# Low parts of x for graphs 2 to 7 on VectorE instead of GpSimd, with new instruction orders and PSUM banks, in a graph attention and self-attention kernel

### Which function is being tuned?

```python
def _gat_heads(x, adj, W, a):
    Wh = jnp.einsum('bnf,hfo->bhno', x, W)
    f1 = jnp.einsum('bhno,ho->bhn', Wh, a[:, :O])
    f2 = jnp.einsum('bhno,ho->bhn', Wh, a[:, O:])
    e = f1[:, :, :, None] + f2[:, :, None, :]
    e = jnp.where(e > 0, e, LEAKY_ALPHA * e)
    e = jnp.where(adj[None, None] > 0, e, NEG_INF)
    attn = jax.nn.softmax(e, axis=-1)
    return jnp.einsum('bhnm,bhmo->bhno', attn, Wh)
...
    h = jax.nn.elu(_gat_heads(enc_inputs, adj, W_heads, a_heads))
    h = jnp.transpose(h, (0, 2, 1, 3)).reshape(B, N, -1)
    out = _gat_heads(h, adj, W_out[None], a_out[None])[:, 0]
    out = jax.nn.elu(out)
    ffn = jnp.maximum(out @ w1 + b1, 0.0) @ w2 + b2
    y = ffn + out
    return (y - mu) / jnp.sqrt(var + LN_EPS) * ln_gamma + ln_beta
...
    q = split_heads(h @ Wq.T + bq)
    k = split_heads(h @ Wk.T + bk)
    v = split_heads(h @ Wv.T + bv)
    scores = jnp.einsum('bhqd,bhkd->bhqk', q, k) * scale
    scores = jnp.where(mask, -jnp.inf, scores)
    attn = jax.nn.softmax(scores, axis=-1)
    out = jnp.einsum('bhqk,bhkd->bhqd', attn, v)
    return out @ Wo.T + bo
...
    x = _layernorm(x + _L0_gnn_ref(x, ...))
    x = _layernorm(x + _L1_gnn_ref(x, ...))
```

### What was edited?

The low parts of x for graphs 2 to 7 move from GpSimd to VectorE, with one semaphore for all eight instead of two. All other operations stay as they are, in number, size and engine. The order of steps is new on all four engines, and nearly all PSUM banks are assigned anew. The diff is cut to the early steps, some late ones and the code.

```diff
     "tensor": [
-        ("features0", (1, 3, 5, 19, 24, 26, 36, 80)),
-        ("spread_a", (2, 4, 6, 8)),
-        ("features1", (7, 9, 10, 11, 22, 46, 49, 58)),
-        ("features2", (12, 13, 15, 17, 27, 31, 34, 56)),
-        ("scores1", (14, 16, 18, 20, 37, 40, 44, 62)),
-        ("project_bv", (23,)),
-        ("attend3", (148, 158, 164, 174, 180, 190, 194, 196)),
-        ("out_projection", (155, 170, 173, 182, 186, 193, 197, 198)),
+        ("features0", (1, 2, 5, 11, 20, 24, 44, 61)),
+        ("spread_a", (3, 4, 6, 9)),
+        ("features1", (7, 8, 10, 12, 21, 35, 39, 67)),
+        ("features2", (13, 14, 16, 18, 22, 27, 37, 38)),
+        ("scores1", (15, 17, 19, 26, 34, 36, 47, 56)),
+        ("project_bv", (108,)),
+        ("attend3", (147, 155, 163, 174, 184, 186, 194, 196)),
+        ("out_projection", (159, 171, 175, 182, 188, 190, 197, 198)),
...
     "vector": [
-        ("x_lo", (0, 3)),
+        ("x_lo", (0, 2, 3, 5, 14, 19, 27, 28)),
-        ("w_lo0", (2,)),
-        ("w_lo1", (4,)),
-        ("fold_heads", (5, 6, 7, 8)),
-        ("fold_split", (9,)),
-        ("bias_bo", (17,)),
-        ("elu1a", (23, 26, 35, 49, 54, 66, 88, 95)),
+        ("w_lo0", (4,)),
+        ("w_lo1", (6,)),
+        ("fold_heads", (7, 8, 9, 10)),
+        ("fold_split", (11,)),
+        ("elu1a", (25, 32, 41, 52, 62, 72, 77, 95)),
+        ("bias_bo", (138,)),
...
     "scalar": [
-        ("x_hi", (0, 1, 3, 4, 16, 27, 29, 50)),
-        ("w_hi", (2, 5, 6)),
-        ("wh_out0", (7, 8, 11, 25, 40, 46, 58, 96)),
+        ("x_hi", (0, 2, 3, 4, 18, 20, 29, 40)),
+        ("w_hi", (1, 5, 7)),
+        ("wh_out0", (6, 10, 12, 13, 35, 46, 78, 81)),
...
     "gpsimd": [
-        ("x_lo_rest", (0, 1, 4, 6, 9, 17)),
-        ("w_lo2", (2,)),
-        ("wout_sum", (3,)),
-        ("wo_lo", (5, 7, 8, 11)),
-        ("em_loa", (12, 16, 19, 22, 26, 30, 37, 38)),
-        ("x_beta", (13, 15, 21, 24, 25, 34, 36, 58)),
+        ("w_lo2", (0,)),
+        ("wout_sum", (1,)),
+        ("x_beta", (2, 5, 18, 24, 27, 37, 39, 52)),
+        ("wo_lo", (3, 4, 6, 8)),
+        ("em_loa", (7, 11, 13, 16, 20, 23, 29, 33)),
...
 BANKS = {
-    "as": (1, 3, 0, 2),
-    "wh0": (0, 2, 4, 3, 5, 3, 5, 0),
-    "wh1": (1, 5, 1, 0, 1, 3, 0, 3),
-    "wh2": (1, 2, 1, 2, 4, 7, 1, 7),
+    "as": (2, 0, 4, 0),
+    "wh0": (0, 1, 3, 2, 3, 4, 1, 0),
+    "wh1": (5, 2, 5, 1, 1, 7, 4, 6),
+    "wh2": (0, 2, 0, 2, 0, 2, 5, 0),
...
@@ -197,7 +196,6 @@
 }
 
 WARM = 18
-FIRST_X = 2
 PLAIN = 2
 
 
@@ -376,7 +374,7 @@
             sem(n) for n in ("a_spread_mm", "folded_split", "second_scores_folded", "bv_projected_mm"))
         s_attnhi, s_attnlo, s_bqs, s_gatb2, s_x1bo = (
             sem(n) for n in ("attention_hi_ready", "attention_weights_ready", "bq_scaled", "gat_b2_ready", "x1_bo_ready"))
-        s_xhi, s_xlo, s_xlo_rest = sem("xt_hi_ready"), sem("xt_lo_ready"), sem("xt_lo_rest_ready")
+        s_xhi, s_xlo = sem("xt_hi_ready"), sem("xt_lo_ready")
         s_whmm = [sem(f"wh{c}_mm") for c in range(CH)]
         s_s1, s_mask1, s_nm1, s_e1, s_r1, s_p1, s_p1tmm = (
             sem(n) for n in ("s1_mm", "masked1", "minus_m1_ready", "e1_ready", "r1_ready", "p1_ready", "p1t_mm"))
@@ -492,7 +490,7 @@
                         last = mm(dst[:, 0:CW], xt[:, g, k, :], w_in[:, k, 0:CW], start=(k == 0), stop=(k == KT - 1))
                     last.then_inc(s_whmm[0], 1)
                     return
-                pe.wait_ge(*((s_xlo, g + 1) if g < FIRST_X else (s_xlo_rest, g - FIRST_X + 1)))
+                pe.wait_ge(s_xlo, g + 1)
                 wait_once(pe, s_wlo[c], 1)
                 if c == CH - 1:
                     wait_once(pe, s_fold, 2)
@@ -816,7 +814,7 @@
 
             def k_out(p):
                 act.wait_ge(s_kmm, p + 1)
-                wait_once(act, s_xlo_rest, GRAPHS - FIRST_X)
+                wait_once(act, s_xlo, GRAPHS)
                 wait(act, s_sc, 8 * (p - R_QK + 1))
                 for t in range(KT):
                     last = activation(kt[p % R_QK][:, t, :, :], pair_tile("k", p)[:, t, :, :], ACT.Identity,
@@ -1169,13 +1167,6 @@
         def _(pool):
             P = nc.gpsimd
 
-            def x_low(i):
-                g = FIRST_X + i
-                pool.wait_ge(s_xhi, g + 1)
-                b = g % R_XT
-                P.tensor_tensor(xt_lo[b][:, :, :], xt[:, g, :, :], xt_hi[b][:, :, :].bitcast(fp32),
-                                ALU.subtract).then_inc(s_xlo_rest, 1)
-
             def w_low(c):
                 pool.wait_ge(s_whi[c], 1)
                 P.tensor_tensor(w_lo[:, :, chunk(c)], w_in[:, :, chunk(c)], w_hi[:, :, chunk(c)].bitcast(fp32),
@@ -1242,7 +1233,7 @@
             pool.wait_ge(s_ones, 2)
             run("gpsimd", {
                 "spread_r3": spread_r3,
-                "x_lo_rest": x_low, "w_lo2": lambda _: w_low(2), "attn_lo": attn_lo, "wout_sum": sum_w_out,
+                "w_lo2": lambda _: w_low(2), "attn_lo": attn_lo, "wout_sum": sum_w_out,
                 "em_loa": lambda g: em_low(g, 0), "em_lob": lambda g: em_low(g, 1), "wo_lo": w_out_low, "x_beta": x_beta, "gat_b2": gat_plus_b2, "x1_bo": x1_plus_bo,
                 "inverse_std0": lambda g: inverse_std(0, g),
                 "inverse_std1": lambda g: inverse_std(1, g), "inverse_std2": lambda g: inverse_std(2, g),
```

More of the change, by code:

```diff
@@ L12 @@
         ("warm", (0,)),
-        ("features0", (1, 3, 5, 19, 24, 26, 36, 80)),
-        ("spread_a", (2, 4, 6, 8)),
[3 rows of a table removed]
-        ("colsum", (21,)),
-        ("project_bv", (23,)),
[3 rows of a table removed]
-        ("features_out_a", (39, 43, 55, 64, 75, 87, 95, 100)),
-        ("features_out_b", (41, 48, 60, 71, 77, 91, 102, 105)),
[3 rows of a table removed]
[L28 to L31, removed]
@@ L32 @@
-        ("queries", (118, 136, 150, 166)),
-        ("keys", (121, 134, 153, 167)),
[6 rows of a table removed]
-        ("out_projection", (155, 170, 173, 182, 186, 193, 197, 198)),
+        ("features0", (1, 2, 5, 11, 20, 24, 44, 61)),
+        ("spread_a", (3, 4, 6, 9)),
[3 rows of a table added]
+        ("colsum", (23,)),
[3 rows of a table added]
+        ("features_out_a", (40, 46, 53, 62, 75, 82, 93, 99)),
+        ("features_out_b", (43, 48, 57, 71, 80, 88, 97, 102)),
[3 rows of a table added]
+        ("transpose_gat", (69, 83, 90, 101, 107, 120, 123, 131)),
+        ("ffn_up", (72, 87, 98, 110, 113, 125, 128, 135)),
@@ L41 @@
+        ("ffn_down", (78, 91, 105, 114, 117, 132, 134, 140)),
+        ("transpose_x1", (104, 109, 127, 133, 145, 148, 157, 161)),
+        ("project_bv", (108,)),
+        ("queries", (116, 137, 152, 166)),
+        ("keys", (119, 136, 151, 169)),
[6 rows of a table added]
+        ("out_projection", (159, 171, 175, 182, 188, 190, 197, 198)),
     ],
     "vector": [
-        ("x_lo", (0, 3)),
+        ("x_lo", (0, 2, 3, 5, 14, 19, 27, 28)),
         ("a_split", (1,)),
-        ("w_lo0", (2,)),
-        ("w_lo1", (4,)),
@@ L47 @@
-        ("fold_heads", (5, 6, 7, 8)),
-        ("fold_split", (9,)),
-        ("masks", (10,)),
[3 rows of a table removed]
-        ("bias_bo", (17,)),
-        ("attn_hi", (20, 34, 50)),
-        ("elu1a", (23, 26, 35, 49, 54, 66, 88, 95)),
[L56 to L59, removed]
[21 rows of a table removed]
-        ("at_norm", (208, 222, 232, 238, 249, 263, 270, 272)),
[4 rows of a table removed]
-        ("final_norm", (254, 258, 261, 269, 274, 285, 286, 287)),
+        ("w_lo0", (4,)),
@@ L87 @@
+        ("w_lo1", (6,)),
+        ("fold_heads", (7, 8, 9, 10)),
+        ("fold_split", (11,)),
+        ("masks", (12,)),
+        ("masks_late", (13,)),
[5 rows of a table added]
+        ("attn_hi", (30, 36, 65)),
+        ("wo_out", (39, 46, 55, 71, 84, 97, 113, 123)),
+        ("wo_fold", (42, 48, 59, 76, 85, 103, 118, 131)),
[16 rows of a table added]
+        ("bias_bo", (138,)),
[5 rows of a table added]
+        ("at_norm", (209, 226, 240, 246, 263, 267, 278, 279)),
[4 rows of a table added]
+        ("final_norm", (245, 259, 269, 275, 276, 291, 292, 293)),
     ],
     "scalar": [
-        ("x_hi", (0, 1, 3, 4, 16, 27, 29, 50)),
@@ L90 @@
-        ("w_hi", (2, 5, 6)),
-        ("wh_out0", (7, 8, 11, 25, 40, 46, 58, 96)),
-        ("wh_out1", (9, 10, 12, 17, 37, 65, 72, 95)),
-        ("wo_hi", (13, 14, 30, 38)),
[3 rows of a table removed]
[L97 to L111, removed]
[4 rows of a table removed]
-        ("rb_out", (152, 164, 172, 178, 185, 191, 198, 199)),
+        ("x_hi", (0, 2, 3, 4, 18, 20, 29, 40)),
@@ new lines @@
+        ("w_hi", (1, 5, 7)),
+        ("wh_out0", (6, 10, 12, 13, 35, 46, 78, 81)),
+        ("wh_out1", (8, 9, 11, 19, 38, 45, 62, 89)),
+        ("wo_hi", (14, 15, 16, 44)),
[3 rows of a table added]
+        ("colsum_out", (30,)),
+        ("p1t_out", (31, 34, 43, 60, 65, 76, 88, 100)),
+        ("exp_ha", (37, 47, 55, 68, 69, 86, 92, 105)),
+        ("exp_hb", (39, 49, 54, 67, 74, 85, 97, 109)),
+        ("em_hia", (42, 53, 59, 70, 82, 96, 101, 111)),
```

(34 more changed lines are left out.)

### What did one profiled run look like?

The page is one execution under the profiler, slowest core; times in us unless marked ns, Lnnn a source line. Parts: engine busy times, 40 slices in busy tenths (PEclk is TensorE's granted clock), DMA queues, the critical chain, the costliest instruction groups (busy, mean ns, idle before and its releaser), DMA issues.

```text
span 163.5 us, 4870 instructions; the slowest of 8 cores (161.4 to 163.5 us)
## 1 busy us (share of the span) xinstructions
PE 151.1 (92%) x1224; PEld 131.8 (81%) x1224; DVE 128.3 (78%) x386; ACT 124.2 (76%) x426; POOL 75.8 (46%) x93
## 2 busy tenths in 40 slices
PE   5997999999999999999999989999999799999960
PEld 2445998999999989989998978988988679789640
DVE  1459409767789795979899899899989989598693
ACT  4244599999999999794856336559999999999900
POOL 0043491676853086772769643266331122253413
PEclk9998699999999999999999999999999999999998
DMA  4899993000000000000000000000000000001112
GB/s 62 229 309 329 289 301 129 0 0 4 2 0 4 2 0 2 6 0 0 4 2 0 0 6 0 2 4 0 0 6 2 0 4 2 6 0 36 66 64 98
DMA packets 4210, 8.05 MB, mean 49 GB/s; under 512 B 468, under 2 KB 2772, under 8 KB 3928
## 3 DMA queue, kind: packets, MB, share of 16 engines
q1 hardware_dynamic: 4128, 7.74, 15.6%
q10 hardware_dynamic: 56, 0.01, 0.0%
HBM read 6.70 MB, written 1.05 MB: 47 GB/s over the span
## 4 chain that ended last, share of the span: by engine, by line
PE 65%; issue 11%; DVE 9%; ACT 6%; DMA 4%; SPq 1%; DVEq 1%; POOLq 0%; POOL 0%; ACTq 0%
PE psum L533 6%; PE psum L578 5%; PE psum L503 5%; DMA e_all<-w_heads 4%; PE psum L504 4%; PE psum L657 4%; PE psum L505 4%; PE psum L586 3%; PE psum L648 3%; PE psum L685 3%; PE psum L544 3%; PE psum L514 2%; PE psum L545 2%; PE psum L546 2%; ACT e_all L848 2%
## 5 line engine op out<-in xcount | busy, mean ns | idle before, releaser
L1194 POOL TENSOR_TENSOR em_lo<-em_all,em_hi 128x512 fp32r<-128x512 f32 x16 | 21.7, 1360 | 15.7 <-ACT em_hi L763 15.7
L1240 POOL TENSOR_TENSOR rstd<-ve,neg_half 128x1 f32<-128x1 f32 x24 | 14.6, 610 | 28.6 <-DVE ve L1056 28.6
L848 ACT ACTIVATE e_all<-e_all,nb 128x128 f32<-128x128 f32 x64 | 24.9, 402 | 0.0
L544 PE MATMUL psum<-wout_hi,em_lo 128*128 128x256 f32 x64 | 19.7, 307 | 0.1
L545 PE MATMUL psum<-wout_lo,em_hi 128*128 128x256 f32 x64 | 18.0, 282 | 0.0
L546 PE MATMUL psum<-wout_hi,em_hi 128*128 128x256 f32 x64 | 18.0, 282 | 0.0
L721 ACT ACTIVATE wh<-psum,one 128x344 f32<-128x344 f32 (+1 forms) x24 | 13.6, 602 | 5.4 <-PE psum L505 5.2
L533 PE MATMUL psum<-p1t,wh 128*128 128x128 f32 x128 | 16.8, 278 | 0.5 <-DVE em_all L1012 0.3
L503 PE MATMUL psum<-w_hi,xt_lo 128*128 128x344 f32 x44 | 16.4, 374 | 0.3 <-DVE p3t_all L947 0.2
L533 PEld LDWEIGHTS psum<-p1t,wh 128*128 128x128 f32 x128 | 15.4, 191 | 1.4 <-issue 1.3
L504 PE MATMUL psum<-w_lo,xt_hi 128*128 128x344 f32 x44 | 14.7, 334 | 0.0
(11 more groups left out here) (150 smaller groups left out, 478.8 us busy)
## 6 DMA issues: line engine op xcount, KB each, us to landing
x_all<-w_out SPq DMA_DIRECT2D x1, 1024.0 KB, 10.8
xn<-x SPq DMA_DIRECT2D x1, 1024.0 KB, 15.2
out<-fin SPq DMA_DIRECT2D x8, 128.0 KB, 1.7
ffn_w<-w_ffn SPq DMA_DIRECT2D x1, 768.0 KB, 11.5
tail<-w_attn SPq DMA_DIRECT2D x3, 256.0 KB, 14.3
e_all<-w_heads SPq DMA_DIRECT2D x2, 344.0 KB, 6.2
xt<-x_t SPq DMA_DIRECT2D x1, 512.0 KB, 7.8
e_all<-w_heads SPq DMA_DIRECT2D x1, 336.0 KB, 7.9
```

What stands on the lines that cost most here:

```text
L544: mm(dst, lo, wout_hi[:, t, :], start=(t == 0), stop=False)
L848: last = activation(e3[g % R_E3][:, i, :], e3[g % R_E3][:, i, :], ACT.Exp, bias=nb3[g][:, i:i + 1], accum_out=sum3[g][:, head:head + 1])
L1194: P.tensor_tensor(em_lo[g % R_EL][:, part, :], em[g % R_EM][:, part, :], em_hi[g % R_EL][:, part, :].bitcast(fp32), ALU.subtract).then_inc ...
L1240: P.tensor_tensor(rstd[i][g][:, :], ve[i][g][:, :], neg_half[:, :], ALU.pow).then_inc(s_rstd[i], 1)
```

### How long did it take before?

| | before |
| --- | --- |
| median of 3 runs | 165.27 us (164.23 to 167.06) |
| the profiled execution's own time | 165.0 us |
| its span, slowest core (all cores) | 163.5 us (161.4 to 163.5) |
| TensorE matmuls busy | 151.1 us, 92% of the span |
| VectorE busy | 128.3 us, 78% |
| ScalarE busy | 124.2 us, 76% |
| GpSimd busy | 75.8 us, 46% |
| mean granted TensorE clock, this core (all cores) | 0.986 (0.986 to 0.997) |

### What was predicted before the run?

TensorE was taken to bound the kernel, its matmuls busy for 133.5 of 137 us between 20 and 157 us. The terms gave 165.3 - 1.2 - 0.5 - 0.3 = 163.3 us; the prediction was 163.4 us, range 160.8 to 166.4 us.

### Did it help?

Change in run time: +1.4%.

| | before | after |
|---|---|---|
| median us (runs) | 164.88 (164.23 to 167.06) | 167.21 (166.59 to 170.15) |
| profiled execution, us | 165.0 | 167.26 |
| its span, us (slowest core) | 163.5 (core 0) | 165.5 (core 7) |
| spans of the eight cores, us | 161.4 to 163.5 | 163.0 to 165.5 |

After over before is 1.0135, with a 95% interval of 1.0084 to 1.0185. The kernel is about 2.2 us slower; 163.4 us and a small gain were forecast. Every ratio and interval in this document leaves out executions in which the cores of one die ran longer at a lower granted clock.

What follows compares the result with a forecast made beforehand.

Steps and rivals of the forecast that it cites:

- The gain of 1.2 us at the start: Start, TensorE: the third attention-vector broadcast gets a bank already free, so its 1.19 us wait for ScalarE goes; about 1.2 us.
- The half microsecond from the clock: Around 16 us: a denser start saves part of at most 1.9 us lost to the lower clock, say 0.5 us.
- The net gain of 0.3 us in the middle: Long middle of TensorE's work: new gaps and closed gaps about cancel, at a net gain of 0.3 us.
- the move alone is worth about nothing: About 4.9 us leaves GpSimd, 3 to 4 us joins VectorE, mostly before 40 us; by itself worth close to nothing.
- the end hardly changes: End: last attention and projection steps keep their TensorE places; the 7 us with 0.92 us busy stay.
- The way to the other side: Attention stage: VectorE, with 3 to 4 us more work, runs late and holds TensorE by 3 us, giving 167 us.

### Why was the prediction wrong?

**What the outcome came from.** The new orders of VectorE and GpSimd put long GpSimd subtractions beside VectorE instructions whose results TensorE is about to need, and both engines then take longer. This is the main cause. The kernel went from 164.9 to 167.2 us, a ratio of 1.0135. The kernel before has such stretched instructions too, up to 1.78 us in place of 0.69, with 0 to 1.1 us of waiting behind it, and VectorE's busy time rose by little more than the six added subtractions (128.3 to 131.0 us, of which 2.5 are theirs). So the loss is in where they lie, not in how many there are. There are two new places, each worth about 1 us.

- The one that picks out the slowest core lies near 30 us. GpSimd waits for x to land and then subtracts twice to make the low parts of the weights of the second round of attention. On a core where x lands by 28.5 us, these lie beside VectorE's masking and normalising, which go from 0.69 us to as much as 1.76 and 1.50 us, and TensorE waits 1.2 us for the transposed attention rows in place of 0.3. Those cores spanned 164.5 to 165.5 us, the others 163.0 to 163.8. With these subtractions cut to 16 of 256 columns, and the rest filled with zeros by one early instruction, the kernel took 165.9 to 166.0 us in the three executions without a core at a lower clock, and the slowest core spanned 164.3 to 164.5 us in place of 164.8 to 165.5. Its ratio was 1.0003 (0.996 to 1.0045), on a chip where the kernel before took 165.8 us. That is about 1 us of the loss; the median of the full-clock cores stayed at 163.5 us.
- The second lies on every core, at 64 and 86 to 90 us, where the ELU behind the second round of attention comes late on VectorE after instructions stretched beside GpSimd, and holds TensorE for 0.5 and 0.9 us. Putting it one place earlier removed both waits, and the median of the full-clock cores went from 163.5 to 162.6 us. With this and the short subtractions it was 162.2 us, against 162.1 us before. So both together account for the loss of such a core. They did not make the kernel faster: in each execution one core had a clock of 0.97 to 0.99 and ended last, and the time was 167.1 us, with a ratio of 1.0104.

**The gain of 1.2 us at the start failed.** The prediction took a wait of 1.19 us for the third broadcast from the profile of one core and counted it for the kernel. It stood on core 0 only; the other seven cores had 0 to 0.5 us. The slowest core sets the time, and the next one was at 162.3 us beside 163.5, so this gain and the clock's together could give at most 1.2 us, not 1.7. And the new order brought an early wait of its own, 0.2 to 1.0 us on four of the eight cores, since its second broadcast waits for a bank that ScalarE must read: summed over the cores, the early wait was 2.3 us before and 2.3 us after. On core 7 there is a further wait of 1.0 us at 20.7 us, behind three copies of the weights of the second round of attention, which ScalarE makes from 19.3 us on, after their load has landed and ahead of its copy of the head features that TensorE needs.

**The half microsecond from the clock failed for the same reason.** The lower clock (0.83 granted between 10 and 20 us, matmuls of 0.49 in place of 0.32 us) was that of core 0. The others were at the full 2.4 GHz there already. Such a core is not rare: in 21 of 35 executions of the kernel before the slowest core had a mean granted clock below 0.99. That the profiled execution has one is typical, and on which core it comes was not found; whether the new order makes it rarer is not shown.

**The net gain of 0.3 us in the middle failed, and this is the step that turned the sign.** The prediction took new and closed gaps in the long middle to cancel. They did not. Of the open gaps of 3.3 us on core 7 the change closed a wait of 1.0 us for the transposed x1 and some smaller ones, and opened so many that the sum came to 7.4 us there, and 5.1 us on a core where x lands late. That is 1.4 us on every core by the medians (162.1 to 163.5 us) and up to 2 us more on the cores where x lands early. The prediction bounded what could be won by counting idle time, and set no such bound on what could be lost.

**That the move alone is worth about nothing was right.** In the kernel before, with all eight subtractions of x on VectorE and nothing else changed, the ratio was 1.0027 (0.9985 to 1.0068). The work added to VectorE was put at 3 to 4 us, from rows of 0.43 to 0.96 us that give 2.6 to 5.8 us for six; at a median of 0.42 us it was about 2.5 us.

**That the end hardly changes was nearly right.** From TensorE's end to the end of the span it is 5.5 to 5.6 us in both. But at 155 to 158 us there is a new wait of 0.6 us for a normalised attention result, on all cores; what it is worth by itself was not tried.

**The way to the other side had the right time for the wrong reason.** It named 167 us, from VectorE being loaded with 3 to 4 us more in the attention stage. VectorE did run late and hold TensorE, and the time was 167.2 us. But its load was no cause in the old order, as the move alone shows. It was late because single instructions took 1.5 to 1.8 us in place of 0.7 us, and one 1.08 in place of 0.27 us, beside GpSimd. So the 167 us were met by luck.

**What stays open.** In several of the variants one core of eight fell to about half clock for some microseconds after an early wait of 0.5 to 1.6 us, and others with a wait of up to 1.8 us did not; which condition decides was not found. Moving GpSimd's subtractions ahead of the wait for x, which leaves nothing out of the computation, gave 1.0192: that collision went, and another came at 44 us. In the run where both places were repaired the whole kernel was no faster than the changed kernel on the same chip. So no order was found that has the change's benefits without its cost.

### What carries over to other kernels?

Before a wait or a low clock is priced from the slowest core, compare it on all cores: one that stands on a single core is worth at most the distance to the next one. In a reordering, look at each long GpSimd instruction and ask which VectorE instructions will run beside it, those with two inputs first, and how soon TensorE needs their results; a GpSimd step that waits for a load passes that load's jitter on to everything behind it, so the collision comes on some cores and not on others. The sign to look for is an instruction of one form whose longest duration is twice its shortest, followed by a wait of TensorE. The first alone says little: the kernel before has it as well, at 1.78 against 0.69 us.

### What did the runs show of the hardware?

Durations beside GpSimd were larger than I had thought: a 128x512 product went from 0.68 to 1.76 us, a 128x256 operation with a scalar, of one tensor input, from 0.27 to 1.08 us, a 128x512 cast from 0.41 to 1.51 us, while the pair of GpSimd subtractions grew from 2.50 to 3.42 us and a VectorE reduction stayed at 0.67.

Taking a wait away near the start went together with a far larger cost. In two variants the second broadcast of the attention vectors got another PSUM bank, so that TensorE no longer waited up to 1.3 us at 10 us. Nearly all cores were then granted 0.81 of the clock, between the levels of 1.2 and 2.4 GHz, from 12 us to the end, and in the profile of the first took 175.1 to 177.5 us in place of about 162. The Trainium skill, "TensorE: Matmul & The Clock Gate", section "Seeing it yourself", tells of a peak-current limiter that takes a whole die to 13/16 of the clock (81.2%). The value agrees with the 0.81 here. The extent does not: in an execution of the unchanged kernel after, cores of one die differ, and there the measurement decides:

```profile
core 1: 177.5 us, clock 0.825
core 2: 163.3 us, clock 0.994
```

Cores 0 and 1 of this die are held at 0.82, cores 2 and 3 are not. As this shows, the lower clock also comes with the wait in place: in 7 of 32 executions of the new order with that bank unchanged, against 2 of 45 of the kernel before and of the kernel with the move alone. With the other bank it came in 8 of 8. These are only two kernels, and both ran on another chip than the other variants. So that the bank is the reason is suggested and not shown; how it comes about was not found out.
